# One selective-scan layer with a convolution, rebuilt so that three images are in work at once

### Which function is being tuned?

```python
xz = x @ in_proj_w.T + in_proj_b                 # 96 -> 2 x 192 channels
xin, z = split(xz, 2)
u = silu(depthwise_conv3x3(xin) + conv_b)        # 192 channels, 1024 pixels
dt, Bv, Cv = split(x_proj_w @ u, [6, 16, 16])
delta = softplus(dt_proj_w @ dt + dt_proj_b)     # 192 x 1024
# scan over the 1024 pixels, 192 channels x 16 states, A = -exp(A_log)
h = exp(delta * A) * h + delta * u * Bv
y = sum_over_states(h * Cv) + u * Ds
y = (y - mean) * rsqrt(var + 1e-5) * ln_g + ln_b # over the 192 channels
out = (y * silu(z)) @ out_proj_w.T + out_proj_b
x = x + out
```

### What was edited?

`scan_layer` is gone; `conv_scan_layer` runs L2 in unrolled stages. In the turn of image n, between its 24 tiles, the engines also finish image n-1 (z, norm, gate, output projection) and prepare image n+1 (projection, convolution, softplus). Tables give the tile at which each side product is issued on TensorE; ScalarE takes it 4 tiles later and VectorE 3 tiles later in their own order. All side products share one PSUM bank of 512 columns. The rows of B and C are stored to DRAM and read back, broadcast, by DMA; ScalarE copies B into PSUM. The 64 channels of the second block are folded: the first 512 pixels lie on partitions 0 to 63 and the others on 64 to 127. The rings hold 3 decays, 3 states and 2 reads. The nine taps of the first 128 channels stay on VectorE, two per tile at tiles 5 to 9; those of the other 64 stay on TensorE at tile 5.

```diff
--- before.py
+++ after.py
@@ -276,520 +276,6 @@
...
@@ -1407,6 +893,619 @@
+CONV_TILES = NP * NBLK
+CONV_FINISH = {("z", 0): (2, 2), ("z", 1): (3,), ("shift", 0): (12, 12), ("cent", 0): (13, 14), ("cent", 1): (15,),
+               ("var", 0): (17, 18), ("out", 0): (19, 20)}
+CONV_PREPARE = {("u", 0): (0, 0), ("u", 1): (1, 1), ("conv", 1): (5,), ("bc", 0): (8,), ("dt", 0): (9, 10),
+                ("dt", 1): (11,), ("sum", 0): (16, 16), ("sum", 1): (17,)}
+CONV_TAPS = {5: (0, 1), 6: (2, 3), 7: (4, 5), 8: (6, 7), 9: (8,)}
+CONV_ACT = {14: (("exp", 0),), 15: (("log", 0),), 16: (("one", 0), ("less", 0)), 17: (("exp", 1), ("log", 1)),
+            18: (("one", 1), ("less", 1), ("relu", 0)), 19: (("relu", 1),)}
+CONV_ACT_SIDES = ("u", "bc", "dt", "sum", "z", "cent", "var")
+CONV_POOL = {14: ("gap", 0), 16: ("gap", 1), 18: ("du", 0), 19: ("du", 1)}
+CONV_SILU_AT, CONV_RSTD_AT, CONV_Y_AT, CONV_ADD_AT, CONV_STORE = 11, 22, 3, 23, 4
+
+
+class Stage:
+
+
+    def __init__(self, number, before):
+        self.number = number
+        self.done = number - 1 if number > 0 else None
+        self.next = number + 1 if number + 1 < B else None
+        tables = [t for t, use in ((CONV_FINISH, self.done is not None), (CONV_PREPARE, self.next is not None)) if use]
+        self.sides = sorted((t, key, i) for table in tables for key, ts in table.items() for i, t in enumerate(ts))
+        self.index = {(key, i): before + n for n, (_, key, i) in enumerate(self.sides)}
+        self.end = before + len(self.sides)
+
+    def use(self, key, i):
+        return self.index[key, i]
+
...
+            def copy_block(image, q):
+
+                sp.wait_ge(sp_du, image * NJ + q // 2 + 1)
+                if image > 0:
+                    sp.wait_ge(decay_ready, (image - 1) * NT + NT - NBLK + q + 1)
+                copy_rows(delta2, delta, q, delta2_in[q])
+                if image > 0:
+                    sp.wait_ge(injected, (image - 1) * NT + NT - NBLK + q + 1 + INJECT0)
+                copy_rows(du2, du, q, du2_in[q])
+
+            def store_bc(stage):
+
+                wait_side(sp, stage.use(("bc", 0), 0))
+                sp.dma_start(bc_dram[stage.next, :, :], dbl[0:2 * NS, :]).then_inc(bc_stored, 16)
...
+            def side(stage, key, i):
+
+                kind, j = key
+                n, s = stage.use(key, i), slice(i * HALF, (i + 1) * HALF)
+                folded, parts = False, []
+                rows = 128
+                if kind == "u":
+                    rows = (128, BLK)[j]
+                    parts = [(w_u[:, j * 128:j * 128 + rows], g_half(stage.next, s))]
+                elif kind == "conv":
+                    wait_side(pe, stage.use(("u", 1), 1))
+                    folded = True
+                    parts = [[(conv_diag[:, k, :], padded_b[:, k // 3 + h * H // 2:k // 3 + (h + 1) * H // 2,
+                                                           k % 3:k % 3 + W]) for h in range(2)] for k in range(9)]
+                elif kind == "bc":
+                    pe.wait_ge(u_ready, (stage.next + 1) * 2)
+                    folded = True
+                    parts = [[(w_bc_a[:, :], u[0][:, t]) for _, t in halves()],
+                             [(w_bc_b[quarter(h), :], u[1][quarter(h), :]) for h in range(2)]]
+                elif kind == "dt":
+                    wait_side(pe, stage.use(("bc", 0), 0))
+                    if j == 0:
+                        parts = [(w_dt[:, 0:128], dbl[:, s])]
+                    else:
+                        folded = True
+                        parts = [[(w_dt[:, 128:128 + BLK], dbl[:, t]) for _, t in halves()]]
+                elif kind == "sum":
+                    pe.wait_ge(sp_relu, stage.next * NJ + j + 1)
+                    parts = [(ident, e_of[j][:, s]), (minus_w[:, :], l_of[j][:, s]), (ident, delta[j][:, s])]
+                elif kind == "z":
+                    if j == 0:
+                        parts = [(w_z[:, 0:128], g_half(stage.done, s))]
+                    else:
+                        folded = True
+                        parts = [[(w_z[:, 128:128 + BLK], g_half(stage.done, t)) for _, t in halves()]]
+                elif kind == "shift":
+                    pe.wait_ge(silued, 2 * stage.done + 2)
+                    rows, parts = C, [(w_ob_a[:, :], gate[0][:, s]), (w_ob_b[quarter(i), :], gate[1][quarter(i), :])]
+                elif kind == "cent":
+                    pe.wait_ge(y_out, 5 * stage.done + 5)
+                    if j == 0:
+                        parts = [(cent_w[:, :], y[0][:, s]), (less_w[quarter(i), :], y[1][quarter(i), :])]
+                    else:
+                        folded = True
+                        parts = [[(less_w[:, 0:BLK], y[0][:, t]) for _, t in halves()],
+                                 [(cent_w[quarter(h), quarter(h)], y[1][quarter(h), :]) for h in range(2)]]
+                elif kind == "var":
+                    wait_side(pe, stage.use(("cent", 1), 0))
+                    parts = [(mean_w[:, :], sq_a[:, s]), (mean_w[quarter(i), :], sq_b[quarter(i), 0:HALF])]
+                else:
...
+                            m = nc.tensor.matmul(side_ps[quarter(h), :], lhs, rhs, skip_group_check=True, **flags)
+                    else:
+                        m = nc.tensor.matmul(side_ps[0:rows, :], part[0], part[1], **flags)
+                m.then_inc(side_ready, 1)
+
+            for _, key, i in head.sides:
+                side(head, key, i)
+            for turn in turns:
+                number = turn.number
+                for t, (p, c) in enumerate(tiles):
+                    for at, key, i in turn.sides:
+                        if at == t:
+                            side(turn, key, i)
+                    if t == 0:
+                        pe.wait_ge(y_free, number + 1)
+                    pe.wait_ge(multiplied, number * NT + t + 1 + MULT0)
+                    for i, s in halves():
+                        m = nc.tensor.matmul(y_ps[quarter(i), c, :], fold[:, :], read[:, t % READS, s],
+                                             start=t < NBLK, stop=t >= NT - NBLK, skip_group_check=True)
+                    m.then_inc(y_added, 1)
+                    if t in SKIP_AT:
+                        k = SKIP_AT.index(t)
+                        for i, s in halves():
+                            if k < 2:
+                                lhs, rhs = skip_diag[quarter(k), 0, quarter(k)], u[0][quarter(k), s]
+                            else:
+                                lhs, rhs = skip_diag[quarter(i), 1, quarter(i)], u[1][quarter(i), :]
+                            nc.tensor.matmul(y_ps[quarter(i), k, :], lhs, rhs, start=False, stop=False,
+                                             skip_group_check=True)
+            for _, key, i in tail.sides:
+                side(tail, key, i)
+
+
...
+            def take(stage, key, i):
+
+                kind, j = key
+                n, s = stage.use(key, i), slice(i * HALF, (i + 1) * HALF)
+                act.wait_ge(side_ready, n + 1)
+                if kind == "u":
+                    to, r = ((padded_a, 128), (padded_b, BLK))[j]
+                    if j == 0:
+                        act.wait_ge(conved_s, stage.next * 9)
+                    ins = nc.scalar.activation(to[0:r, 1 + i * H // 2:1 + (i + 1) * H // 2, 1:W + 1],
+                                               side_ps[0:r, :].rearrange("p (h w) -> p h w", w=W), ACT.Identity,
+                                               bias=in_bias[j][0:r, 0, j:j + 1])
+                elif kind == "bc":
+                    act.wait_ge(bc_stored, stage.next * 16)
+                    nc.scalar.copy(dbl[:, 0:HALF], side_ps[0:BLK, :])
+                    ins = nc.scalar.copy(dbl[:, HALF:L], side_ps[BLK:128, :])
+                elif kind == "dt":
+                    if i == 0:
+                        for q in ((0, 1), (2,))[j]:
+                            act.wait_ge(delta2_in[q], stage.next * per_block[q])
+                    bias = dt_bias[j][:, j:j + 1]
...
+            def silu(stage):
+
+                if stage.done is not None:
+                    wait_side(act, stage.use(("z", 1), 0))
+                    for g in gate:
+                        nc.scalar.activation(g[:, :], g[:, :], ACT.Silu).then_inc(silued, 1)
+                if stage.next is not None:
+                    n = stage.use(("conv", 1), 0)
+                    act.wait_ge(side_ready, n + 1)
+                    act.wait_ge(sp_du, stage.next * NJ)
+                    nc.scalar.activation(u[1][:, :], side_ps[:, :], ACT.Silu, bias=conv_b[1][:, 1:2]).then_inc(u_ready, 1)
+                    act.wait_ge(conved_s, (stage.next + 1) * 9)
+                    nc.scalar.activation(u[0][:, :], conved[:, :], ACT.Silu, bias=conv_b[0][:, 0:1]).then_inc(u_ready, 1)
+                    act.wait_ge(u_ready, stage.next * 2 + 2)
+                    act.sem_inc(side_free, 1)
```

(71 more changed lines are left out.)

776 lines of the change are left out of this document (331 added, 445 removed).

### What does the profiler show before the change?

The page is one execution under the profiler, slowest core; times in us unless marked ns, Lnnn a source line. Parts: engine busy times, 40 slices in busy tenths (PEclk is TensorE's granted clock), DMA queues, the critical chain, the costliest instruction groups (busy, mean ns, idle before and its releaser), DMA issues. The chain is left out here.

```text
span 4272.7 us, 26967 instructions
## 1 busy us (share of the span) xinstructions
PE 2987.1 (70%) x5884; PEld 707.9 (17%) x5896; DVE 3319.1 (78%) x2168; ACT 2051.9 (48%) x2246; POOL 2301.0 (54%) x984
## 2 busy tenths in 40 slices
PE   4678778878887870246565655567877888878786
PEld 1111111111111110112121111111111111111111
DVE  1899999999999935754555555199999999999992
ACT  2466565565656622132323232345656656566562
POOL 0576777767767730022222223167767776776772
PEclk9677787787877855676767676567888778777775
DMA  1655646546455520010101010155555563655651
GB/s 36 141 126 125 158 104 145 139 117 157 122 135 133 129 50 15 5 30 0 29 0 29 0 29 0 43 135 138 132 137 121 135 149 101 153 131 130 145 129 40
DMA packets 127571, 402.77 MB, mean 94 GB/s; under 512 B 29783, under 2 KB 30685, under 8 KB 127117
## 3 DMA queue, kind: packets, MB, share of 16 engines
q1 hardware_dynamic: 127436, 401.47, 39.1%
HBM read 273.98 MB, written 6.29 MB: 66 GB/s over the span
## 5 line engine op out<-in xcount | busy, mean ns | idle before, releaser
L1310 POOL TENSOR_TENSOR L_read<-L_state,L_c_rows 128x1024 f32<-128x1024 f32 x768 | 1809.0, 2362 | 754.5 <-DVE L_state L1401 466.8
L1401 DVE TENSOR_TENSOR_SCAN L_state<-L_decay,L_b_ps 128x1024 f32<-128x1024 f32 x768 | 1756.0, 2286 | 29.6 <-DVE L_b_ps L1386 1.9
L1123 PE MATMUL L_y_ps<-L_read,L_fold 128*64 128x512 f32 x3072 | 1260.0, 916 | 394.0 <-POOL L_read L1310 374.4
L1386 DVE TENSOR_TENSOR L_b_ps<-L_du,L_b_ps 128x1024 f32<-128x1024 f32 x768 | 937.5, 1221 | 263.3 <-issue 174.2
L1246 ACT ACTIVATE L_decay<-L_delta,L_a_neg 128x1024 f32<-128x1024 f32 x768 | 876.3, 1145 | 401.7 <-DVE L_state L1401 400.6
L660 POOL TENSOR_TENSOR L_read<-L_state,L_c_rows 128x1024 f32<-128x1024 f32 x96 | 225.5, 2349 | 792.2 <-DVE L_state L765 792.2
L1236 ACT COPY L_b_ps<-L_b_rows 128x1024 f32<-128x1024 f32 x256 | 260.1, 1016 | 336.2 <-DVE L_state L1401 215.2
L1123 PEld LDWEIGHTS L_y_ps<-L_read,L_fold 128*64 128x64 f32 x3072 | 188.8, 162 | 1357.0 <-POOL L_read L1310 1008.8
L1103 PE MATMUL L_side_ps<-g_cm,L_w_u 96*128 (+1 forms) x216 | 188.4, 963 | 82.5 <-ACT L_u L1164 43.2
L619 ACT ACTIVATE L_decay<-L_delta,L_a_neg 128x1024 f32<-128x1024 f32 x96 | 110.2, 1148 | 281.0 <-DVE L_state L765 238.0
L1103 PE MATMUL L_side_ps<-L_dbl,L_w_dt 128*128 128x512 f32 x216 | 196.5, 1008 | 58.7 <-ACT L_delta L1173 26.2
(11 more groups left out here) (272 smaller groups left out, 2870.8 us busy)
## 6 DMA issues: line engine op xcount, KB each, us to landing
L_c_rows<-L_bc_dram SPq DMA_DIRECT2D x516, 256.0 KB, 4.0
L_b_rows<-L_bc_dram SPq DMA_DIRECT2D x516, 256.0 KB, 4.2
L_delta<-L_delta SPq DMA_DIRECT2D x228, 256.0 KB, 5.2
L_du<-L_du SPq DMA_DIRECT2D x164, 256.0 KB, 5.5
L_du<-L_u SPq DMA_DIRECT2D x64, 256.0 KB, 6.0
L_bc_dram<-L_dbl SPq DMA_DIRECT2D x36, 128.0 KB, 3.4
x_cm<-in_x SPq DMA_DIRECT2D x1, 1536.0 KB, 8.8
out_y<-x_cm SPq DMA_DIRECT2D x1, 1536.0 KB, 7.1
```

Of the source, the lines that this page charges most:

```text
L1123: m = nc.tensor.matmul(y_ps[i * BLK:(i + 1) * BLK, c, :], fold[:, :], y_half(t, o, i), start=first, stop=last, skip_group_check=True)
L1310: nc.gpsimd.tensor_tensor(read[:, t % READS, :], state[:, t % STATES, :], c_rows[:, g % 2, :], ALU.mult).then_inc(multiplied, 1)
L1386: nc.vector.tensor_tensor(to[:, :], du2[:, d * NBLK + c, :], row[:, :], ALU.mult).then_inc(injected, 1)
L1401: nc.vector.tensor_tensor_scan(state[:, t % STATES, way], decay[:, t % DECAYS, way], fed[:, way], 0.0, ALU.mult, ALU.add).then_inc(scanned, 1)
```

### What were the times without the change?

| | us |
|---|---|
| median of three runs | 4275.49 (4271.16 to 4276.16) |
| profiled execution, time / span | 4274.85 / 4272.7 |
| L2: first DMA issue | 1773.08 |
| L2, image 0: first scan tile starts / last scan ends | 1859.99 / 1965.63 |
| L2: last addition to x_cm ends | 2666.06 |
| L3: first scan tile starts / last addition to x_cm ends | 2781.10 / 4264.21 |

### What did the forecast say?

L2 was taken as bound by latency, each image waiting for its own preparation and finish. Head 95, tiles 345, taps and finishing products 50, stalls 35 and tail 65 sum to 590 us, 303 under 893: 3972 us, range 3930 to 4035.

### Faster or slower?

The kernel now needs 6.6% less time.

The kernel takes 3993.62 us (median of four runs, 3978.91 to 3998.89) against 4273.97 us: ratio 0.9339, 95% interval 0.9313 to 0.9364, so 280 us or 6.6% faster. The profiled execution took 3994.56 us, span 3992.8 us. The layer L2 itself goes from 893.0 us to 612.3 us (first DMA issue at 1777.73, last addition to x_cm ending at 2390.00); its 280.7 us are the whole gain.

What follows compares the result with a forecast made beforehand.

Steps and rivals of the forecast that it cites:

- The strongest rival: L2, from a follow-up run, not the prediction: row delivery and folding bring the gain; unoverlapped time within 60 us of 3994; no chance given.
- The strongest way to end slower: L2 tiles: side products do not overlap, each costs DVE about 5 us; image 223 us, kernel 4434 us; any slowdown 0.02.
- Ends of the layer: L2 before its first tile and after its last scan: head about 95 us from the first DMA, tail 65 us.
- The middle: L2 from first tile to last scan: 345 us for 96 tiles, 50 for taps and finishing products, 35 for stalls.
- the taps' term: L2 between tiles: convolution taps on DVE stay at 11.3 us an image and hide nowhere, 34 us for three images.
- TensorE's load: L2 turns: PE becomes dense, 3.1 products per tile against L3's 2; 4.7 us per tile, 113 an image, against DVE's 103.
- The 35 us put down as stalls: L2 tiles: 35 us added for dense PE work and for doubled products in the one bank.

### Why was the prediction right, and where it was off?

**The main cause is the overlap of the images.** The layer before was a chain: 112.8 us of each image's 218.5 us had no scan tile in them. With the new layer kept in all parts but run without overlap (prepare, 24 tiles, finish, then the next image) the kernel took 4281 us, beside 4268 us for the kernel before on the same chip. With the overlap it takes 3994 us. Putting the preparation of the next image between the tiles brought 180 us, putting the finish of the last one there another 108 us (4281, 4101 and 3994 us; the first two are one run each). The prediction named this mechanism and forecast 3972 us; the 3994 us measured lie in its range of 3930 to 4035 us.

**The strongest rival is out.** That the gain came from how the rows reach the tiles, and from the folding, is refuted by the unoverlapped run. Rows by DMA do make 24 tiles faster, 88.1 us instead of 105.6 us an image, but without overlap the rest grows from 112.8 to 131.3 us. What the traces show in this rest are single products in one bank with a round trip to ScalarE each, softplus steps on GpSimd (2.36 us for a step that VectorE did in 1.22 us), and a lower granted clock (0.56 against 0.69, with TensorE busy 87 against 69 us); no run separates them. Over one whole image of 220 us without overlap the mean granted clock was 0.55, in the two full overlapped turns 0.86 and 0.85. So a part of what the overlap brought may be the clock that it gave back; no run shows how much. The parts that make an image alone longer cost little once they lie between tiles.

**The strongest way to end slower was priced too high.** The prediction said that, should each of an image's 24 side products cost VectorE a round trip of 5 us, an image would take 223 us and the kernel 4434 us. That sum counts preparation and finish four times, but each lies only three times between the tiles. By the prediction's own terms it is 95 + 345 + 50 + 3 x 120 + 65 = 915 us for the layer, 22 us more than the 893 us of the layer before, so a kernel of about 4298 us. It did not come: the waits for side products inside the tiles were 11 us in all.

**Ends of the layer: close.** The head was forecast at 95 us from the first DMA to the first tile and took 91.7 us (1777.73 to 1869.39); the tail was forecast at 65 us and took 64.9 us (2325.1 to 2390.0). The head was taken from the old layer's 87 us and the tail from the next layer's 74 us, but the 8 us added to one and the 9 us taken off the other were not worked out from any row; that they fit is in part luck.

**The middle: 430 us forecast, 456 us measured, and the step that failed is the taps' term.** The nine taps on VectorE were priced at 11.3 us an image, as they run with nothing else going, 34 us for three images. They took 54.5 us. Between tiles a tap meets GpSimd's multiplication; of two taps in a row the first mostly takes about 1.3 us and the second 3.3 us, and the multiplication is stretched from 2.35 to 3.30 us. With GpSimd's multiplications cut to 64 of 1024 columns at those tiles, every tap but the first of an image took at most 1.29 us, the stretch from the first tile to the last scan 435 us instead of 456, and the kernel 3969 us. So the taps account for about 20 of the 26 us that the middle missed. The other 5 us lie in the tiles with their waits: the prediction had 345 + 35 us for them, with 3.59 us for a tile that no row of it gives (in the new trace, tiles without side work on VectorE come every 3.56 us). The head, 3 us shorter than forecast, takes back a part, which leaves the 22 us of the whole kernel. The trace before could give only half of this: it had the tap alone, and no tap beside GpSimd.

**A step that was off without harm: TensorE's load.** The prediction scaled the next layer's 3.0 us per tile by the count of products to 4.7 us per tile, 113 us an image, and feared a bound there. TensorE was busy for 79 us of a 122 us turn, 3.3 us per tile. The scaling took the price of a product at a mean clock of 0.76, and in the full turns the clock was 0.86; that alone makes 4.1 us of the 4.7, and the rest of the difference is not explained by any run. TensorE was also less busy in these turns (79 of 122 us) than in the next layer (1153 of 1449 us). The 35 us put down as stalls for this were spent otherwise: VectorE was idle for 56 us in the tile stage, 26 us of them for the copies of delta * u at the starts of turns, 14 us for the row of B behind other work of ScalarE, about 9 us for the second of two products issued for the same tile; the rest is small gaps. So stalls were rightly allowed for, but for another reason than the one they came from.

**The start of a turn.** In the first change of image, the queue issued the row of C at 1971.85 (just behind the end of the GpSimd multiplication, at about 1971.7, that by the code has to be done before that buffer is filled again), B at 1972.98 and the copies of delta only at 1974.31; GpSimd had finished the first block's delta * u at 1965.9. VectorE then waited 7.75 us. VectorE's last product with the old delta * u of this block had ended at 1966.6. That the copies stood behind the rows in one queue is read from the trace; another order was not tried.

**What the row of B had cost before** was shown on the old kernel. A second PSUM buffer alone changed nothing (4272 us, ratio 1.0005, interval 0.9996 to 1.0015). With TensorE also spreading B before it waited for ScalarE's copy of C, the kernel took 4202 us, 69 us less than the kernel before beside it (ratio 0.9839, interval 0.9822 to 0.9855); this order with a single buffer was not tried. The new layer takes B and C off TensorE altogether, and its waits for the row of B are 14 us instead of 79.

### What carries over to other kernels?

Where each item passes through a long serial chain before and after its heavy loop, moving the chain of the neighbours between the tiles can be worth most of it (here 288 us of about 394, three changes of image at 131 us), even if the rearranged chain, run alone, is longer. Price what moves there by its duration beside its new neighbours: an elementwise VectorE instruction with both inputs in SBUF, beside a busy GpSimd, by up to the sum of both (here 3.3 us for 1.3 and 2.4 us). And before adding a buffer against a wait, look at what the producer did just before it: an engine that works in order may be held by something else in its list.

### What did the runs show of the hardware?

VectorE and GpSimd took turns when both inputs of VectorE's instruction lay in SBUF. Kernel after, timeline, the GpSimd instruction beside the pair of taps at 1905.40 shown above, and the same instruction beside a scan:

```profile
1905.57 3.31 POOL L1394 TENSOR_TENSOR L_read<-L_state,L_c_rows 128x1024 f32<-128x1024 f32 x1 [4.63 <-DVE L_state L1502]
```

```profile
1943.77 2.36 POOL L1394 TENSOR_TENSOR L_read<-L_state,L_c_rows 128x1024 f32<-128x1024 f32 x1 [1.09 <-DVE L_state L1502]
```

The first tap (1905.40 to about 1906.7) goes ahead and GpSimd waits about 0.95 us for it; then GpSimd runs its 2.36 us, to 1908.88, and the second tap ends at 1909.95, 1.07 us later. The scan and the product with a row of B, whose second input lies in PSUM, keep their 2.29 and 1.22 us beside GpSimd. The Trainium skill, page "SBUF — State Buffer", section "Who interferes with whom", says that a VectorE instruction with two SBUF inputs contends with a GpSimd instruction that reads SBUF, that the shared port pair is an exclusive lock, and that the order of issue decides who blocks. The trace agrees: 3.34 us for the second tap and 3.31 us for the multiplication, against 1.29 and 2.36 us alone. A scalar_tensor_tensor with two SBUF tensors falls under it here. The first tap of an image, a tensor_scalar with one large input, also went from 0.75 us alone to 1.65 us between tiles.

TensorE's granted clock differed with the order of the same work. One whole image without overlap, and the second turn of the new kernel, in the windows view:

```profile
1865.00:2085.00 220.00, 135.93 (x234) 28.32 (x234) 99.58 (x64) 70.46 (x80) 65.95 (x29) 0.55 0.21 54
```

```profile
1983.74:2106.09 122.35, 79.15 (x233) 20.05 (x234) 104.78 (x65) 65.17 (x77) 69.91 (x29) 0.86 0.38 96
```

It was 0.55 over the image without overlap, so mostly at the 1.2 GHz level, with TensorE busy for 136 of 220 us, and 0.86 over the overlapped turn, with 79 of 122 us, for the same number of products.
